# Attention on one core: the projection of the values moved behind those of queries and keys

### What does this kernel compute?

```python
kqv = x @ W_kqv                       # x: 32 x 256 x 128
k, q, v = jnp.split(kqv, 3, axis=-1)  # 16 heads of 8 features
bias = m * rel                        # m per head, rel = key - query position
score = jnp.einsum('bqhd,bkhd->bhqk', q, k) / sqrt(128) + bias
score = jnp.where(causal, score, -inf)
attn = softmax(score)
out = jnp.einsum('bhqk,bkhd->bqhd', attn, v)
x = layernorm(x + out)
...                                   # gated MLP, selective scan, experts
```

### What does the change do?

The order of the projections becomes x, queries, queries, keys, keys, values. The numbers of the bank's uses, the engines' places for their parts, and the waits follow: ScalarE makes each split one unit earlier and copies the values in unit 6; VectorE evacuates one unit earlier and makes its last split at the end of unit 5, behind the maxima, where it made it at the beginning of unit 6; the wait for the values goes from the scores to the first product with the values.

```diff
-PROJ_AT = [0, 1, 3, 5, 6, 7]
+PROJ_AT = [0, 7, 1, 3, 5, 6]
+VALUES = 1
+PROJ_ORDER = [0, 2, 3, 4, 5, VALUES]
...
                 pe.wait_ge(qk_done, 4 * b + 3)
-                pe.wait_ge(pj_free, USES * b + PROJ_AT[1] + 1)
                 ge(pe, exp_done, UNITS * b + u - 1)
...
                 pe.wait_ge(pt_done[q], HG * b + r + 1)
+                if u == 0:
+                    pe.wait_ge(pj_free, USES * b + PROJ_AT[VALUES] + 1)
...
                     if has_next and u < PROJ:
-                        project(np_, nj, u)
+                        project(np_, nj, PROJ_ORDER[u])
...
-                    if has_next and u in (1, 2):
-                        evacuate(np_, nj, u - 1)
+                    if has_next and u == 1:
+                        evacuate(np_, nj, 0)
                     if u == 1 and has_prev:
                         store_attended(b - 1, 1)
                     if u % TPB == 0:
                         store_probsT(p, j, u)
-                    if has_next and 3 <= u < PROJ + 1:
-                        split_high(np_, nj, u - 1)
+                    if has_next and 2 <= u < PROJ:
+                        split_high(np_, nj, PROJ_ORDER[u - 1])
+                    if has_next and u == PROJ:
+                        evacuate(np_, nj, VALUES)
...
-                    if has_next and u == PROJ:
-                        split_last(np_, nj)
                     if u + TPB < UNITS:
                         maxima(p, j, u + TPB)
                     elif has_next:
                         maxima(np_, nj, u + TPB - UNITS)
-                    if has_next and 2 <= u < PROJ:
-                        evacuate(np_, nj, u)
+                    if has_next and 1 <= u < PROJ - 1:
+                        evacuate(np_, nj, PROJ_ORDER[u])
+                    if has_next and u == PROJ - 1:
+                        split_last(np_, nj)
...
                 if has_next:
                     split(np_, nj, 2)
                     split(np_, nj, 3)
+                    split(np_, nj, 4)
                 if has_prev:
                     pool.wait_ge(ln_var, TPB * b)
                     rsqrt(pool, TPB, ln_eps, b, ln_rstd)
-                if has_next:
-                    split(np_, nj, 4)
```

More of the change, by code:

```diff
@@ L756, in attention_pe @@
             pe.wait_ge(s_wprep, W_PREP)
-            for k in range(PROJ):
+            for k in PROJ_ORDER:
                 project(0, 0, k)
@@ L1131, in batch @@
                         store_probsT(p, j, u)
-                    if has_next and 3 <= u < PROJ + 1:
-                        split_high(np_, nj, u - 1)
+                    if has_next and 2 <= u < PROJ:
+                        split_high(np_, nj, PROJ_ORDER[u - 1])
+                    if has_next and u == PROJ:
+                        evacuate(np_, nj, VALUES)
             act.wait_ge(s_setup, 2)
-            for k in range(2):
-                evacuate(0, 0, k)
-            for k in range(2, PROJ):
+            evacuate(0, 0, 0)
+            for k in PROJ_ORDER[1:-1]:
                 split_high(0, 0, k)
+            evacuate(0, 0, VALUES)
             skip(BACK_AT[TPB])
@@ L1455, in attention_dve @@
             dve.wait_ge(x_tok_loaded, 4 * 16)
-            for k in range(1, PROJ):
-                if k > 1:
+            for k in PROJ_ORDER[1:]:
+                if k != VALUES:
                     evacuate(0, 0, k)
```

### What does the profiler show before the change?

How to read it: one execution, slowest core, us unless ns; L and a number is a source line. 1 busy time by engine, 2 the same in 40 slices (tenths; PEclk the granted TensorE clock), 3 DMA queues, 4 the chain that set the end, 5 groups by cost and what they waited for, 6 DMA issues and landing times. The chain is left out here.

```text
span 3382.8 us, 64067 instructions
## 1 busy us (share of the span) xinstructions
PE 2865.5 (85%) x18011; PEld 2230.4 (66%) x18106; DVE 2342.9 (69%) x4679; ACT 1929.9 (57%) x4840; POOL 1657.9 (49%) x1454
## 2 busy tenths in 40 slices
PE   6998898898889999967888888888887299999975
PEld 4666666666668888855666656565655299999961
DVE  3566666666632432437999999899999477777767
ACT  3556656656654543527777777767675055555543
POOL 1112111111133553526698889888898444444431
PEclk9889999999999999989999999999999599999987
DMA  9233333333100000003434343343433522222236
GB/s 241 66 86 86 86 86 86 86 86 86 29 1 1 0 0 0 0 13 152 157 129 167 133 160 138 139 158 135 165 128 124 157 65 63 64 65 64 65 100 182
DMA packets 269494, 317.41 MB, mean 94 GB/s; under 512 B 31951, under 2 KB 238811, under 8 KB 261120
## 3 DMA queue, kind: packets, MB, share of 16 engines
q1 hardware_dynamic: 252544, 281.58, 26.8%
q0 software_dynamic: 16896, 35.17, 3.1%
HBM read 193.36 MB, written 115.97 MB: 91 GB/s over the span
## 5 line engine op out<-in xcount | busy, mean ns | idle before, releaser
L903 PE MATMUL ps<-arena,cst 128*128 128x256 f32 x2048 | 522.3, 400 | 129.3 <-DVE arena L1549 128.5
L1992 POOL TENSOR_TENSOR arena<-arena 128x1024 f32<-128x1024 f32 x256 | 603.0, 2359 | 31.9 <-DVE ps L1539 22.1
L1539 DVE TENSOR_TENSOR_SCAN ps<-ps,arena 128x1024 f32<-128x1024 f32 x256 | 585.2, 2286 | 10.4 <-ACT ps L1259 5.2
L903 PEld LDWEIGHTS ps<-arena,cst 128*128 128x128 f32 x2048 | 392.4, 197 | 243.3 <-DVE arena L1549 173.6
L1320 ACT ACTIVATE arena<-ps,arena 128x128 f32<-128x128 f32 x1088 | 311.6, 370 | 299.9 <-PE ps L1022 299.9
L2135 POOL DMA_INDIRECT results<-arena x272 | 275.3, 1012 | 314.1 <-DVE arena L1802 193.5
L1259 ACT ACTIVATE ps<-arena 128x255 f32<-128x255 f32 x1024 | 426.0, 462 | 0.8
L1902 POOL TENSOR_TENSOR qT<-arena 128x512 fp32r<-128x512 f32 x64 | 81.5, 1274 | 573.6 <-ACT arena L1087 573.6
L1093 ACT ACTIVATE arena<-ps,arena 128x128 f32<-128x128 f32 (+1 forms) x1024 | 347.4, 430 | 21.0 <-DVE arena L1375 21.0
L1022 PE MATMUL ps<-arena 128*128 128x128 f32 x2176 | 294.1, 278 | 40.7 <-DVE arena L1778 38.9
L1375 DVE TENSOR_REDUCE arena<-ps 128x4 f32<-128x512 f32 (+1 forms) x256 | 245.0, 957 | 107.7 <-PE ps L681 98.9
(11 more groups left out here) (215 smaller groups left out, 5326.3 us busy)
## 6 DMA issues: line engine op xcount, KB each, us to landing
arena<-bc_rows SPq DMA_DIRECT2D x64, 2048.0 KB, 9.7
gathered<-arena SPq DMA_DIRECT2D x130, 560.0 KB, 7.7
arena<-gathered SPq DMA_DIRECT2D x272, 70.0 KB, 1.8
arena<-results SPq DMA_DIRECT2D x16, 1024.0 KB, 5.6
results<-arena POOLq DMA_INDIRECT x272
arena<-L_attn_x SPq DMA_DIRECT2D x32, 128.0 KB, 2.2
x_tok<-arena SPq DMA_DIRECT2D x32, 128.0 KB, 2.0
late<-x_tok SPq DMA_DIRECT2D x16, 256.0 KB, 2.7
```

Source lines behind the costliest of these rows:

```text
L903: last = nc.tensor.matmul(y_ps[h], ident, hc[q % RING_OUT][:, s, :], start=False, stop=quad == QUADS - 1 and s == SG - 1)
L1539: nc.vector.tensor_tensor_scan(dA_ps[q % 2].rearrange("p s l -> p (s l)"), dA_ps[q % 2].rearrange("p s l -> p (s l)"), dBu[q % RING_IN].re ...
L1992: nc.gpsimd.tensor_tensor(dBu[q % RING_IN], b_all[j][:, SG * quad:SG * (quad + 1), :], du_s[:, h, :].unsqueeze(1).to_broadcast([P, SG, SEQ ...
```

### What were the times without the change?

| what | value |
|---|---|
| time, median of 3 runs | 3384.65 us (3374.97 to 3384.77) |
| profiled execution, its own time | 3384.67 us |
| its span | 3382.8 us |
| granted TensorE clock over the span | 0.948 |
| 400 to 600 us (attention), share busy: TensorE | 179.51 of 200 us |
| VectorE | 129.19 of 200 us |
| ScalarE | 122.88 of 200 us |
| GpSimd | 35.55 of 200 us |
| granted TensorE clock there | 0.97 |
| attention lasts | from the start to about 900 us |

### Did it help?

Change in run time: -1.3%.

| | before | after |
|---|---|---|
| time, median | 3384.71 us (3374.97 to 3398.07, 4 runs) | 3335.44 us (3333.85 to 3338.67, 4 runs) |
| ratio | | 0.987, 95% interval 0.9838 to 0.9901 |
| span of the profiled execution | 3382.8 us | 3332.0 us |
| granted TensorE clock over the span | 0.948 | 0.961 |

The change made the kernel 49 us faster, where 9 us had been forecast, and the time lies outside the stated range. The times after are also closer together. In the executions of the kernel before that were taken beside the experiments, the time follows the granted clock: of thirteen, the fastest took 3373.3 us at a mean clock of 0.952 and the slowest 3411.9 us at 0.937, and the eleven between lie in order. The four of the kernel after are all at 0.960 or 0.961.

What follows compares the result with a forecast made beforehand. The prediction took the attention loop as mostly TensorE work, with each engine in fixed order; 0.6 us saved less 0.3 us new wait, times 31 batches, gave some 9 us: 3375 us, range 3357 to 3387.

Steps and rivals of the forecast that it cites:

- the 47 us of the whole wait: Attention loop, unit 6: removing TensorE's wait for the last split of the keys would alone save 31 x 1.53 = 47 us.
- TensorE waits 1.53 us a batch for the last split of the keys: Unit 6, next batch's first scores: with keys projected one unit earlier, most of TensorE's 1.53 us wait for VectorE goes.
- Most of it comes back at the transposes of unit 7: Unit 7's transposes need ScalarE's exponentials, which end only 0.35 us earlier, at 511.58; 0.6 us saved of 1.53.
- The first queries cost a new wait of 0.3 us in unit 2: First queries, in unit 1, are evacuated after VectorE's maximum, moving the transposes of attended rows; about 0.3 us new wait remains.
- Sum 0.3 us a batch, 9 us: Attention loop: 0.6 - 0.3 = 0.3 us saved a batch, times 31, some 9 us.
- The way to the slower side: Unit 5's maximum delays VectorE's last split, unit 2's new wait is 0.9 us: 3394 us; slower by over 0.3%: chance 0.15.

### Why was the prediction wrong?

The forecast was 3375 us, 9 us faster; the kernel came out at 3335 us, 49 us faster. **Its main cause is TensorE's granted clock:** before the change about 88 us of the attention ran at 1.2 GHz instead of 2.4, after it none. With nothing but redundant products put into TensorE's wait for the keys, the order of before and its batch of 27.47 us kept, none of it was left either, and the kernel took 3349 us instead of 3384. The earlier keys themselves are worth 11 us, 0.35 us a batch. The 49 us are close to the 47 us of the whole wait, 31 x 1.53, by coincidence: the waiting did return as forecast.

Point by point:

- *TensorE waits 1.53 us a batch for the last split of the keys, and earlier keys take that away.* Right; after the change the scores of unit 6 run almost through.
- *Most of it comes back at the transposes of unit 7, which wait for ScalarE's exponentials; 0.6 us are saved.* Right. They wait 0.83 us there, and the stretch from unit 6's transposes to unit 7's went from 3.73 us (508.57 to 512.30) to 3.15 us (523.20 to 526.35), 0.58 us less.
- *The first queries cost a new wait of 0.3 us in unit 2.* Nearly right: a wait of 0.25 us on the weight load of the transposes of the attended rows.
- *Sum 0.3 us a batch, 9 us.* The schedule gave 0.35 us a batch, 11 us.
- *The way to the slower side, VectorE's split held back by the maximum and a wait of 0.9 us in unit 2.* It didn't happen; the split of the keys, behind the maximum and begun at 523.75 us, held the weight load for the second half of the scores up by 0.20 us. Seen from the maxima its place is the same as before, since "behind the maximum of unit 5" and "at the beginning of unit 6" are one place in VectorE's stream.
- **The step that failed is the silent one, that a batch saved is worth its length at full clock and nothing else.** "Sum: 0.6 - 0.3 = 0.3 us a batch, times 31" has no term for the clock. The clock by stretches showed it before the change: 0.80 from 50 to 100 us, 0.86 to 200 us and 0.97 to 800 us, where the prediction names no clock at all. In the timeline it falls behind TensorE's longest wait of a batch, the 1.53 us: groups of eight transposes go from 1.09 us there to 1.29 and 1.97. Twice the missing share times the length was 88 us at half clock. Three batches around one fall took 5.5 us more than 3 x 27.47 us, with 13.5 us at half clock in them, 0.4 us for each, so up to 35 us could be had. With that term, if all of the falls went, the forecast would have been 3384.7 - 11 - 35 = 3339 us. That all of them would go, no row of the kernel before could tell.

The runs put in numbers how the two terms add up. Schedule is the extra length of a batch at full clock against the kernel after, times 31; clock is 0.4 of the time at half clock, from 50 us up to the last batch:

| kernel | schedule, us | at half clock, us | clock, us | sum | measured against 3335.4 us |
|---|---|---|---|---|---|
| before | 11 | 88 | 35 | 46 | 49 |
| before, wait filled with eight products | 11 | 0 | 0 | 11 | 14 |
| before, wait filled with four | 11 | 10 | 4 | 15 | 17 |
| before, the eight behind the wait | 11 + 30 | 31 | 12 | 53 | 51 (60 in the execution with these rows) |
| after, one pause of 1.94 us put back | 29 | 283 | 113 | 142 | 143 |
| after, idle time in sixteen pieces | 71 | 89 | 36 | 107 | 108 |

The sums agree with the medians within 3 us; in the fourth row the execution whose stretches were read took 7 us more than its sum. Of the 3 us missing with the wait filled by eight, most lie at the start: the first transposes of x1 come at 98.0 us there and at 93.5 us after the change, and the schedule accounts for 1 us of that.

The Trainium skill, page "TensorE: Matmul & The Clock Gate", section "HAM oscillation — how this bites in real kernels", counts the penalty as the time at half rate times one half. Here it was less, 0.4 of that time: with a half, the sum for the pause put back would be 171 us, and 143 were measured. The same page's section "A second HAM failure mode: psum-queue depth-cycling" says that frequent short idle spells between groups of matmuls can also make the clock swing; the run with the idle time in sixteen pieces agrees, with 37 us lost and no single wait shown over 0.56 us.

What stays open: which pattern of idle time exactly brings the clock down. Neither the longest wait alone (with 1.53 us there were 88 us at half clock with the order of before, and 31 us with 1 us of extra products right behind the wait) nor the total decides. Products in the wait shorten it and add work at once, and added work alone took away 57 of the 88 us, so how much is due to the wait's length is not settled. Nothing was tried on the change's own remaining wait of 0.83 us.

### What carries over to other kernels?

Before pricing a wait of TensorE at its length, read the granted clock by stretches where the kernel stands still: 0.97 over 200 us is 12 us at half clock, and some 5 us to be had. If the timeline shows the same group of matmuls at twice its time behind a certain wait, that wait may carry the clock's cost as well, here some 35 us beside 11 us of schedule. Redundant products put into it, the order kept, tell the two apart, and the same products behind it tell how much the added work does by itself. The other way round, a longer wait can cost far more than its length: with one that made a batch 0.95 us longer at full clock, the kernel lost 143 us in 31 batches, 4.6 us each.

### What did the runs show of the hardware?

- With one idle spell of 1.53 us in each batch of 27.46 us, TensorE busy for nine tenths of the time, the clock was now and then at half, 88 us in all; with 0.99 us left of the spell that time was 10 us, with 0.55 us left nothing that the stretches show. The shorter spells came with 0.5 and 1 us of added products.
- With one spell of 1.94 us in a batch the mean clock of the stretches was 0.79 to 0.88, and it cost 114 us beside 29 us of schedule.
- A microsecond at half clock cost 0.4 us in this kernel, because in it TensorE no longer waited for other engines (busy for 10.00 of 10.00 us).
- Extra matmuls can be nearly free: with 30 us of redundant products behind the wait the median was 3386.7 us, ratio 1.0005 (0.9984 to 1.0026), as the time at half clock was 31 us instead of 88.
